# Routing stages of a two-layer block: the order of logits, statistics and placement

**Profiler page.** The page is one execution under the profiler, slowest core; times in us unless marked ns, Lnnn a source line. Parts: engine busy times, 40 slices in busy tenths (PEclk is TensorE's granted clock), DMA queues, the critical chain, the costliest instruction groups (busy, mean ns, idle before and its releaser), DMA issues. The chain is left out here.

```text
span 1455.8 us, 30176 instructions
## 1 busy us (share of the span) xinstructions
PE 1121.3 (77%) x12280; PEld 911.8 (63%) x12280; DVE 942.2 (65%) x1613; ACT 825.6 (57%) x961; POOL 318.3 (22%) x375
## 2 busy tenths in 40 slices
PE   5365689888999999989889896374638956975797
PEld 2154575578888887648888883153318953642697
DVE  4212656789999975579999996133834645763355
ACT  6211444689999933389999986222613325653332
POOL 4744001000000000100000002754262430227244
PEclk9778699999999999999999998687768987987899
DMA  8867300412122100012121203276133442003243
GB/s 251 290 202 226 120 1 1 176 41 89 66 83 89 60 1 1 5 58 89 60 89 60 89 32 106 99 227 196 65 127 93 124 131 76 1 5 131 88 118 99
DMA packets 84586, 140.59 MB, mean 97 GB/s; under 512 B 10574, under 2 KB 71246, under 8 KB 79950
## 3 DMA queue, kind: packets, MB, share of 16 engines
q1 hardware_dynamic: 70276, 102.15, 22.1%
q0 software_dynamic: 13056, 35.87, 6.8%
q10 hardware_dynamic: 1120, 0.66, 0.2%
HBM read 86.62 MB, written 56.27 MB: 98 GB/s over the span
## 5 line engine op out<-in xcount | busy, mean ns | idle before, releaser
L1284 ACT ACTIVATE b_signs<-b_q_everywhere,normed 128x2048 bf16<-128x2048 f32 x224 | 429.2, 1991 | 24.5 <-PE banks L1171 23.3
L1171 PE MATMUL banks<-b_value_parts,b_signs 128*128 128x102 bf16 x8192 | 392.7, 208 | 40.4 <-DVE b_signs L1459 37.9
L1171 PEld LDWEIGHTS banks<-b_value_parts,b_signs 128*128 128x128 bf16 x8192 | 375.8, 97 | 60.1 <-DVE b_signs L1459 50.0
L1459 DVE TENSOR_SCALAR b_signs<-b_q_everywhere,normed 128x2048 bf16<-128x2048 f32 x288 | 350.6, 1275 | 8.3 <-PE banks L1171 8.3
L578 POOL DMA_INDIRECT moe_slots<-normed,slot_of_token x128 | 124.6, 974 | 39.3 <-issue 33.5
L1511 POOL MEMSET b_value_parts<- 128x256 bf16 x2 | 2.6, 1322 | 451.3 <-PE banks L1044 451.3
L391 PE MATMUL banks<-identity,normed 128*128 128x128 f32 x256 | 51.0, 335 | 54.5 <-ACT normed L367 54.5
L340 DVE BATCH_NORM_STATS2 ln_stats<-residual 128x6 f32<-128x256 f32 x192 | 71.1, 416 | 19.4 <-SPq L1703 10.5
L400 PE MATMUL banks<-normed_T,wg 128*8 128x256 f32 x256 | 74.8, 420 | 0.0
L391 PEld LDWEIGHTS banks<-identity,normed 128*128 128x128 f32 x256 | 33.1, 166 | 63.2 <-ACT normed L367 49.7
L367 ACT ACTIVATE normed<-residual,ln_shift,ln_rstd 128x256 f32<-128x256 f32 x128 | 68.7, 586 | 4.2 <-DVE ln_shift L362 4.2
(11 more groups left out here) (279 smaller groups left out, 2360.9 us busy)
## 6 DMA issues: line engine op xcount, KB each, us to landing
b_q_everywhere<-q_rows SPq DMA_DIRECT2D x32, 1024.0 KB, 4.8
normed<-expert_rows SPq DMA_DIRECT2D x6, 1024.0 KB, 10.2
d_rows<-moe_slots SPq DMA_DIRECT2D x40, 129.5 KB, 2.2
f_rows<-moe_slots SPq DMA_DIRECT2D x40, 129.5 KB, 2.2
moe_slots<-a_empty SPq DMA_DIRECT2D x8, 518.0 KB, 10.1
a_rows<-moe_slots SPq DMA_DIRECT2D x16, 259.0 KB, 3.7
moe_empty_slots<-a_empty SPq DMA_DIRECT2D x8, 518.0 KB, 5.4
moe_slots<-moe_empty_slots SPq DMA_DIRECT2D x1, 4144.0 KB
```

What stands on the lines that cost most here:

```text
L1171: ins = nc.tensor.matmul(banks[qt // QPB][:, qt % QPB * VP:(qt % QPB + 1) * VP], t.SG[:, (hh * TB + kt) % RING, qt * P:(qt + 1) * P], t.VO ...
L1284: nc.scalar.activation(t.SG[:, g % RING, :], t.QB[:, hh % 2, :], ACT.Sign, bias=t.NKT[:, kt, hh % H:hh % H + 1]).then_inc(s.sign_a, 1)
L1459: nc.vector.tensor_scalar(t.SG[:, g % RING, :], t.QB[:, hh % 2, :], t.KTM[:, kt, hh % H:hh % H + 1], 2.0, ALU.is_gt, ALU.mult).then_inc(s. ...
```

**Old kernel.**

| what | before |
|---|---|
| time, median of three | 1454.97 us |
| profiled execution: its own time, its span | 1457.31 us, 1455.8 us |
| PE busy | 1121.3 us (77%) |
| DVE busy | 942.2 us (65%) |
| ACT busy | 825.6 us (57%) |
| POOL busy | 318.3 us (22%) |
| mean granted TensorE clock | 0.903 |
| first slots used by POOL, stages one to four | 32.94, 901.78, 1045.31, 1306.56 us |
| last scatter issued, stages two, three, four | 942.96, 1087.00, 1347.82 us |

**Reference program.**

```python
x = x + 0.5 * _L0_ffn_ref(_layernorm(x, axis=-1), L0_ffn_wg, L0_ffn_W, L0_ffn_b)
x = x + _L0_attn_ref(_layernorm(x, axis=-1), L0_attn_Wq, ...)
x = x + 0.5 * _L0_ffn_ref(_layernorm(x, axis=-1), L0_ffn_wg, L0_ffn_W, L0_ffn_b)
x = x + 0.5 * _L1_ffn_ref(_layernorm(x, axis=-1), L1_ffn_Wg, L1_ffn_bg, ...)
x = x + _L1_attn_ref(_layernorm(x, axis=-1), L1_attn_W_in, ...)
x = x + 0.5 * _L1_ffn_ref(_layernorm(x, axis=-1), L1_ffn_Wg, L1_ffn_bg, ...)

# in each of the four mixtures, with xt the normed tokens
logits = xt @ wg                        # (+ bg in L1)
idx = jnp.argmax(softmax(logits), axis=-1)
mask = jax.nn.one_hot(idx, E)
locations = jnp.cumsum(mask, axis=0) - mask   # place of a token in its expert's list
# L0: tokens past the capacity T / E are dropped; L1: none is
```

**Modification.** The routing's loop over pairs is replaced in all four stages. In stages one, two and four the first four pairs are turned, multiplied and turned back with a lag of one before the fifth pair's logits; VectorE then takes the statistics up to tile 20, places the first group, takes the other statistics, and places the second. The groups of tiles whose statistics are taken together are cut anew. Stage three works group by group on all engines. The later mixer stage keeps the old cuts under the name LN_MIX.

```diff
-LN_ALL = ((0, 4), (4, 12), (12, 20), (20, 28), (28, 32))
+LN_MIX = ((0, 4), (4, 12), (12, 20), (20, 28), (28, 32))
+LN_ALL = ((0, 4), (4, 8), (8, 16), (16, 20), (20, 28), (28, 32))
+LN_ADDED = ((0, 4), (4, 8), (8, 16), (16, 24), (24, 32))
+DEVIATION_PAIR = {1: 1, 2: 3, 3: 6, 4: 8, 5: 12}
+FIRST = GROUP // 2
 def pe_route(k, r):
...
-    for n in range(pairs + LAG + 2):
...
+    if r == 2:
+        pe_route_added(k, r)
+        return
+    pe_first_group(k, r, 0)
+    for n in range(FIRST, pairs + 3):
+        if n < pairs:
+            pe_turn(k, r, n)
+        if n == FIRST:
+            pe_count(k, r, 0)
+            continue
+        if n - 3 > FIRST and (n - 3) % FIRST == FIRST - 1:
+            pe_count(k, r, (n - 3) // FIRST)
+        if n - 1 < pairs:
+            pe_logits(k, r, n - 1)
+        if FIRST <= n - 2 < pairs:
+            pe_logits_back(k, r, n - 2)
+
+def pe_first_group(k, r, g):
+    for i in range(FIRST):
+        p = g * FIRST + i
+        if i or g == 0:
+            pe_turn(k, r, p)
+        if i >= 1:
+            pe_logits(k, r, p - 1)
+        if i >= 2:
+            pe_logits_back(k, r, p - 2)
+    pe_logits(k, r, p)
+    pe_logits_back(k, r, p - 1)
+    pe_logits_back(k, r, p)
+
+def pe_route_added(k, r):
+    for g in range(NG):
+        pe_first_group(k, r, g)
+        if g + 1 < NG:
+            pe_turn(k, r, (g + 1) * FIRST)
+        pe_count(k, r, g)
...
 def act_route(k, r):
...
+    for n in range(pairs + 2):
+        if n == FIRST:
+            act_turned(k, r, n - 1)
+            act_logits(k, r, n - 2)
+            act_logits(k, r, n - 1)
+        if n < pairs:
+            for g, (lo, hi) in enumerate(LN_ALL):
+                if lo == 2 * n:
+                    nc.scalar.wait_ge(s.scale, n0 + g + 1)
+            act_norms(k, n)
+        for g, pair in DEVIATION_PAIR.items():
+            if pair == n:
+                act_deviation(k, n0 + g, *LN_ALL[g])
+        if n != FIRST and 1 <= n <= pairs:
+            act_turned(k, r, n - 1)
+        if n >= 2 and n not in (FIRST, FIRST + 1):
+            act_logits(k, r, n - 2)
...
+def act_route_added(k, r, n0):
+    act_deviation(k, n0, *LN_ADDED[0])
+    for g in range(NG):
+        if g:
+            act_deviation(k, n0 + g + 1, *LN_ADDED[g + 1])
+        for i in range(FIRST):
+            p = g * FIRST + i
...
+            act_norms(k, p)
+            if p == 1:
+                act_deviation(k, n0 + 1, *LN_ADDED[1])
+            if i >= 1:
+                act_turned(k, r, p - 1)
+            if i >= 2:
+                act_logits(k, r, p - 2)
+        act_turned(k, r, p)
+        act_logits(k, r, p - 1)
+        act_logits(k, r, p)
...
 def dve_route(k, r):
...
+    groups = LN_ADDED if r == 2 else LN_ALL
+    for g in range(3):
+        dve_statistics(k, stage, n0 + g, *groups[g])
+        dve_scale(k, n0 + g, *groups[g])
+    if r == 2:
+        for g in range(2):
+            dve_place(k, r, g)
+            dve_statistics(k, stage, n0 + 3 + g, *groups[3 + g])
+            dve_scale(k, n0 + 3 + g, *groups[3 + g])
+    else:
+        dve_statistics(k, stage, n0 + 3, *groups[3])
...
+        dve_place(k, r, 0)
+        dve_scale(k, n0 + 3, *groups[3])
+        dve_statistics(k, stage, n0 + 4, *groups[4])
+        dve_scale(k, n0 + 4, *groups[4])
+        dve_statistics(k, stage, n0 + 5, *groups[5])
+        dve_place(k, r, 1)
+        dve_scale(k, n0 + 5, *groups[5])
+    dve_place(k, r, 2)
+    dve_place(k, r, 3)
```

More of the change, by code:

```diff
@@ L52 @@
 CONTEXT_KT = (4, 6, 8, 10, 12)
-LN_ALL = ((0, 4), (4, 12), (12, 20), (20, 28), (28, 32))
+LN_MIX = ((0, 4), (4, 12), (12, 20), (20, 28), (28, 32))
[3 more added lines that the diff above has]
+FIRST = GROUP // 2
 LN_HALF = ((0, 4), (4, 8), (8, 12), (12, 16))
 LN_REST = ((16, 20), (20, 24), (24, 28), (28, 32))
-LN_BASE = {"route0": 0, "attn": 5, "route1": 13, "route2": 18, "mixer": 23, "route3": 28}
+LN_BASE = {"route0": 0, "attn": 6, "route1": 14, "route2": 20, "mixer": 25, "route3": 30}
 ADD_BASE = {"attn": 0, "route2": NT}
@@ L377, in pe_route @@
 def pe_route(k, r):
-    nc, s = k.nc, k.s
-    pairs, at, g0 = NT // 2, r * NT // 2, r * NG
-    wg = k.WG[0 if r < 2 else 1]
+    nc, s, pairs = k.nc, k.s, NT // 2
     if r == 0:
@@ L383, in pe_route @@
         nc.tensor.wait_ge(s.gates_in, 48)
-    for n in range(pairs + LAG + 2):
-        if n < pairs:
[L386 to L422, removed]
@@ new lines, in pe_turn, with pe_logits @@
+def pe_turn(k, r, n):
+    nc, s = k.nc, k.s
+    nc.tensor.wait_ge(s.xn, r * NT + 2 * n + 2)
+    if n >= 3:
+        nc.tensor.wait_ge(s.xtr, r * NT // 2 + n - 2)
+    for i in range(2):
+        for c in range(KD):
+            ins = nc.tensor.transpose(k.bank[n % 3][:, (2 * c + i) * P:(2 * c + i + 1) * P],
+                                      k.XN[:, 2 * n + i, c * P:(c + 1) * P], k.IDENT[:, :])
+    ins.then_inc(s.turned, 1)
+def pe_logits(k, r, p):
+    nc, s, at = k.nc, k.s, r * NT // 2
+    nc.tensor.wait_ge(s.xtr, at + p + 1)
+    if p >= 2:
+        nc.tensor.wait_ge(s.lt, at + p - 1)
+    for c in range(KD):
+        ins = nc.tensor.matmul(k.bank[3 + p % 2][0:E, 0:2 * P], k.WG[0 if r < 2 else 1][:, c, :],
+                               k.XTR[:, p % 3, :, :, :].rearrange("p i k c -> p (i k c)")[:, c * 2 * P:(c + 1) * 2 * P],
+                               start=(c == 0), stop=(c == KD - 1))
+    ins.then_inc(s.logit, 1)
@@ new lines, in pe_logits_back, with pe_count @@
+def pe_logits_back(k, r, p):
+    nc, s, g0 = k.nc, k.s, r * NG
+    g = 2 * p // GROUP
+    nc.tensor.wait_ge(s.lt, r * NT // 2 + p + 1)
+    if 2 * p % GROUP == 0 and g >= 2:
+        nc.tensor.wait_ge(s.pos, g0 + g - 1)
+    for i in range(2):
+        t = (2 * p + i) % GROUP
+        ins = nc.tensor.transpose(k.bank[6 + g % 2][:, t * E:(t + 1) * E], k.LT[r][:, p % 3, i * P:(i + 1) * P],
+                                  k.IDENT[0:E, 0:E])
+    ins.then_inc(s.lgt, 1)
+def pe_count(k, r, g):
+    nc, s = k.nc, k.s
+    before = k.bank[5][:, 0:E * (GROUP + 1)].rearrange("p (e t) -> p e t", e=E)
+    nc.tensor.wait_ge(s.chosen, r * NG + g + 1)
+    nc.tensor.matmul(before, k.UTRI[:, :], k.CHOSEN[:, :, :], start=True, stop=False)
+    for q in range(1, GROUP + 1):
+        ins = nc.tensor.matmul(before[:, :, q:GROUP + 1], k.ONESB[:, :], k.CHOSEN[:, :, 0:GROUP + 1 - q],
+                               start=False, stop=(q == GROUP))
+    ins.then_inc(s.counted, 1)
@@ L427, in act_route @@
     stage, n0 = f"route{r}", LN_BASE[f"route{r}"]
-    pairs, at = NT // 2, r * NT // 2
+    pairs = NT // 2
     if r == 0:
         nc.scalar.wait_ge(s.consts, 1)
+    if r == 2:
+        act_route_added(k, r, n0)
+        return
     act_deviation(k, n0, *LN_ALL[0])
[L432 to L456, removed]
+    for n in range(pairs + 2):
[15 more added lines that the diff above has]
+            act_logits(k, r, n - 2)
     if r < 2:
@@ L459, in act_route, with act_norms, act_turned, act_logits @@
         nc.scalar.activation(k.GAPS[:, :, :], k.GAPS[:, :, :], ACT.Exp).then_inc(s.exps, 1)
+def act_route_added(k, r, n0):
+    nc, s = k.nc, k.s
+    act_deviation(k, n0, *LN_ADDED[0])
[4 more added lines that the diff above has]
+            p = g * FIRST + i
+            for group, (lo, hi) in enumerate(LN_ADDED):
+                if lo == 2 * p:
+                    nc.scalar.wait_ge(s.scale, n0 + group + 1)
+            act_norms(k, p)
[8 more added lines that the diff above has]
+        act_logits(k, r, p)
+def act_norms(k, p):
+    for t in (2 * p, 2 * p + 1):
+        act_normalise(k, t, k.XN[:, t, 0:D]).then_inc(k.s.xn, 1)
+def act_turned(k, r, p):
+    nc, s, at = k.nc, k.s, r * NT // 2
+    nc.scalar.wait_ge(s.turned, at + p + 1)
+    if p >= 3:
+        nc.scalar.wait_ge(s.logit, at + p - 2)
+    nc.scalar.activation(k.XTR[:, p % 3, :, :, :].rearrange("p i k c -> p (i k c)"), k.bank[p % 3][:, :],
+                         ACT.Copy).then_inc(s.xtr, 1)
+def act_logits(k, r, p):
+    nc, s, at = k.nc, k.s, r * NT // 2
+    nc.scalar.wait_ge(s.logit, at + p + 1)
+    if p >= 3:
+        nc.scalar.wait_ge(s.lgt, at + p - 2)
+    if p == 0 and r:
+        nc.scalar.wait_ge(s.stage_end, 5 * (0, 2, 3, 5)[r])
+    nc.scalar.activation(k.LT[r][:, p % 3, :], k.bank[3 + p % 2][0:E, 0:2 * P], ACT.Copy).then_inc(s.lt, 1)
 def dve_route(k, r):
@@ L464, in dve_route @@
     stage, n0 = f"route{r}", LN_BASE[f"route{r}"]
[L465 to L480, removed]
+    groups = LN_ADDED if r == 2 else LN_ALL
+    for g in range(3):
+        dve_statistics(k, stage, n0 + g, *groups[g])
+        dve_scale(k, n0 + g, *groups[g])
+    if r == 2:
+        for g in range(2):
[4 more added lines that the diff above has]
+        dve_statistics(k, stage, n0 + 3, *groups[3])
+        if r == 0:
+            nc.vector.wait_ge(s.consts, 1)
+            nc.vector.wait_ge(s.gates_in, 48)
+        dve_place(k, r, 0)
[7 more added lines that the diff above has]
+    dve_place(k, r, 3)
     if r < 2:
@@ L1573, in act_mixer @@
```

(18 more changed lines are left out.)

**Outcome.** The kernel now needs 1.4% less time.

The kernel after takes 1435.18 us (median of six runs, 1433.36 to 1438.89) against 1454.95 us before: a ratio of 0.9863 with a 95% interval from 0.9842 to 0.9884. The profiled executions took 1434.59 us after and 1457.31 us before.

What follows compares the result with a forecast made beforehand. GpSimd's train of 32 scatters per routing stage was taken to set the end, so earlier first slots move the stage. 1455 us less 7 (stages two and four) and 7 (stage three) gave 1441 us, range 1434 to 1449.

Steps and rivals of the forecast that it cites:

- The mechanism: Routing stages: an earlier first slot moves the whole stage, provided later groups of slots keep one per 10.5 us.
- The train sets the end, and a period of 10.5 us must be kept: GpSimd's 32 scatters per routing stage, about 42 us, set its end; later slot groups must come every 10.5 us.
- Stage one gains nothing: Stage one: its first scatter waits for the DMA that empties the slots, not for the placement, so no gain.
- The term for stages two and four: Stages two and four: slots 4 to 5 us earlier, up to 2 us given back; 3.5 us each, 7 together.
- What was given back at the second group: Stages two and four: up to 2 us lost again at the second group, which stands behind all the statistics.
- The term for stage three: Stage three: 16 tiles instead of 28 before the first placement, slots at about 1036 instead of 1045.3 us; net 7 us.
- The give-back of 2 to 3 us: Stage three, later groups: 2 to 3 us of the earlier first slots are lost again.
- its two reasons: Stage three's give-back: a placement period near 11 us, over the scatters' own, and a last group waiting for a whole chain.
- The way to the other side: TensorE stays at its lower clock, pairs near 3 us, GpSimd starved 6 to 10 us per stage; about 1460 us, slower 0.04.

**Why the prediction was right, and where its sizes were off.**

The forecast was 1441 us, within 1434 to 1449, and the kernel took 1435.18: the right direction and inside the range, though only 1.2 us above its lower end, with 14 us forecast and 19.8 us measured (1454.95 to 1435.18). The mechanism was right, but every term was too small: the sum had 3.5, 7 and 3.5 us for stages two, three and four, and they gave 6.15, 9.15 and 3.99.

**The main cause.** In stages two, three and four GpSimd's train of 32 scatters starts earlier because the slots of the first eight tiles are ready earlier, and the train ends the stage. Measured from the start of each stage, its last scatter comes 6.15, 9.15 and 3.99 us earlier, 19.29 us together. That this start is the cause was shown by holding it back alone: with GpSimd made to wait for the second group's slots, and all else as changed, the three stages grew by 31.1 us, and the kernel took 1465.06 us beside 1451.86 us for the kernel before. That is 0.81% or 11.8 us slower than before, and its last scatters came 11.8 us later than before in all. With stage three's old loops put back alone the stage took 73.78 instead of 64.24 us; with the old loops put back in stages one, two and four, stages two and four together took 10.87 us longer than after the change.

**"The train sets the end, and a period of 10.5 us must be kept" was right.** A scatter still takes 0.96 us with 0.30 us behind it, and a group that is late shows as a gap in the train: 1.49 us at the second group of stage four, 1.50 us in three gaps of stage three. The Trainium skill, Perfetto Trace Analysis, section "DMA Instruction — SWDGE (GPSIMD)", says that the profiler's end of such an instruction is the end of descriptor generation and not of the transfer. The trace agrees: the chain of waits after gives the last scatter 2.55 us from its issue to its landing, where POOL's entry is 0.96 us long.

```profile
1327.19 2.55 DMA moe_slots<-normed,slot_of_token
...
1331.64 2.12 DMA f_rows<-moe_slots
```

The same chain shows, for stage four, that the expert stage's rows are read only behind that landing.

**"Stage one gains nothing" was right.** VectorE wrote the slots of its first group at 29.47 us before and at 21.67 us after, 7.8 us earlier; yet GpSimd opened that group at 32.94 us and at 32.45 us, both times released by the DMA that empties the slots.

**The term for stages two and four was too small.** I had 4 to 5 us for the earlier slots, less up to 2 us at the second group, and so 3.5 us for each. The slots came 6.29 and 5.58 us earlier. The 2.89 us that VectorE waits for the logits, which I took for both stages, is stage four's row; in stage two it waited 4.01 us. In stage four the parts can be read off: the third pair's normed rows began 6.53 us after the stage's start before (1290.83) and 5.32 after (1272.98), since statistics of four tiles instead of eight come first; from there to the placement it took 12.42 us and then 8.06. That is 1.2 us for the smaller cut, which I had not counted, and 4.4 us for the order of the engines' programs, as estimated. I had looked at TensorE and ScalarE alone there, but VectorE has a part in it: it now measures 20 tiles instead of 28 ahead of the first placement. Eight tiles take it 3.2 us and it waited 2.12 us for the logits, so with the 28 tiles the placement would have come about 1.1 us later (an estimate from these rows, not tried). The smaller cut alone, with the old order, brought the slots forward by 1.1 to 1.6 us in stage two and 0.2 to 1.5 us in stage four, depending on which of two profiles of the old cut it is held against. What was given back at the second group was 1.49 us in stage four but 0.15 us in stage two, where I had allowed for as much as in the other. The reason I gave for it, that the second placement stands behind all the statistics, was wrong: VectorE was done with them and waited 1.61 us (stage two) and 1.94 us (stage four) for TensorE's logits.

**The term for stage three was too small at its first step.** Twelve tiles of adds and statistics fewer ahead of the first placement were 10 us by the rows, of which I kept 9; the slots came 11.14 us earlier. What I left out is the step that turns the statistics into means and variances, 0.62 us for eight tiles and 0.36 for four: ahead of the first placement it took 2.24 us before and 1.34 after. The give-back of 2 to 3 us behind it came out at its lower end: 11.14 us became 9.15 at the last scatter. Of its two reasons the first was right, placements 11.36 and 11.92 us apart against a train that asks for 10.5. The last group did wait for a chain of its own, 7.43 us for its logits, but that left a gap of only 0.16 us in the train. With eight of the twelve tiles put back ahead of the first placement the first slots came 7.45 us later and 6.88 of the 9.15 us were gone.

**The way to the other side came only in small.** I feared that TensorE, stop and go, would stay at its lower clock and starve the later groups by 6 to 10 us per stage. The mean granted clock of stage four was 0.77 after and 0.72 before, and most pairs behind the first group came every 1.76 us (their logits began at 1286.66, 1288.42, 1290.18 and 1291.95). But the product of the pair ahead of these, the first of the second group, was slow:

```profile
1281.64 0.66 PE L438 MATMUL banks<-identity,normed 128*128 128x128 f32 x4 [0.70 <-ACT normed L373]
1282.71 0.21 PE L474 MATMUL banks<-chosen_bf,upper_bf 128*128 128x72 bf16 x1 [0.41 <-DVE chosen_bf L616]
...
1282.97 1.05 PE L438 MATMUL banks<-identity,normed 128*128 128x128 f32 x4
...
1283.95 1.88 PE L449 MATMUL banks<-normed_T,wg 128*8 128x256 f32 x4
```

Between the first placement (1281.04) and 1286.66 us the granted clock was 0.70, and 1.00 from there to the second placement. In stage two it was 1.00 all the way from the first placement to the second, and the same product took 1.03 us. That product and the turns on either side of it cost 1.6 us more in stage four than in stage two (1.05, 1.88 and 0.97 us against 0.63, 1.03 and 0.66), about as much as the two give-backs differ (1.49 and 0.15 us). So the lower clock very likely makes most of that gap; it was read from the traces and not tried on its own.

What stays open is small: the profiled spans differ by 3.2 us more than the three stages explain, in stretches that the change leaves alone and that differ by 2 to 6 us among all the profiles of this study. Why the clock fell there in stage four and not in stage two is open as well.

**What to carry to other kernels.**

Where one engine works off a long train at a fixed pace, look for the row that ends its first wait: what stands on the path to the first batch costs its full length, and what the other engines do later costs nothing as long as each batch keeps the train's pace. Shorten both sides of that first wait (here fewer tiles measured, and fewer pairs in flight), and compare the period of the later batches with the train's before trusting the whole gain. To prove such a cause, hold the train's start back and leave everything else: if the gain is its start, the time grows by what the train's end was put off (here 31.7 and 31.1 us).

**What was not expected of the hardware.**

An order with a shorter lag and visible waits did not lower TensorE's clock over the stage: the mean granted clock of stages two, three and four was 0.74, 0.71 and 0.72 before and 0.76, 0.74 and 0.77 after, from each stage's start to just behind its last scatter, with 196 matmul records in each. The stages as a whole run between its two levels (1.2 and 2.4 GHz). In single stretches a small difference in the waits went with a different clock: behind the first group's logits TensorE waited 0.70 us in stage two and was granted 1.00, and in stage four it waited 0.70 and then 0.41 us and was granted 0.70 up to the next pair. A product of the same shape took 1.03 us in the one and 1.88 us in the other.
